# Cross-attention and two expert layers on one core: scores read the transposed input as the host laid it out

## The chip, the cores and the metric

The kernel runs on one core of a Trainium2 chip. A core has five engines with a queue of instructions each: TensorE (PE) multiplies matrices and turns tiles, VectorE (DVE) and ScalarE (ACT) work element by element, GpSimd (POOL) does the same and issues gathers and scatters, SyncE (SP) issues most transfers. They wait for one another through semaphores. The metric is the device time of one execution in microseconds; lower is better. Times shown are medians of several runs.

## What is computed

x is 4 batches of 1024 tokens with 256 features. The reference, cut:

```python
t   = layernorm(x)                          # eps 1e-5, no gamma
q   = (ln(t, ln_gamma) @ Wq)                # normalised a second time, gamma
k,v = split(ctx @ Wkv)                      # 77 context rows per batch, plus one learned null row
att = softmax(mask(q k^T / 8)) v            # 8 heads of 64
a   = tanh(ln(att @ Wo, out_gamma)) + t
m   = moe(a)                                # 8 experts, top 2, capacity 256 per batch, relu
x   = x + tanh(m + a)
x   = x + ffn(layernorm(x))                 # 8 experts, top 2, gelu, plus a shared expert
```

The part of interest is the score q k^T. Since q is linear in the normalised row, the kernel never forms q: it multiplies the row by MQ, a 256x624 matrix per batch, which is Wq times that batch's keys for all 8 heads.

## The kernel before

It is written by hand: each engine has its own program, and semaphores order them. Rows are worked on in pairs of 128-row tiles, 16 pairs in all (NP_), four to a batch. The stretch that matters is the attention stage, the first 262 us or so. After it come 32 tile pairs of the first expert layer, 16 of the shared expert and 39 of the routed second layer, in which TensorE multiplies 128x256 tiles nearly without a gap.

**The opening.** SP loads the context, the key half of Wkv, WqT, the first batch of x (X, all rows of x stay in SBUF), the value half, Wo, the other batches and small parameters. TensorE multiplies the keys (kv_product, L551), folds WqT with the keys into MQ for batch 0 (query_fold, L558), then multiplies the values. ScalarE empties each result: keys into KB (L863, L864), MQ with a scale that carries gamma per row of MQ (gscale, L872), values into VB (L893, L894). VectorE meanwhile takes the mean and variance of each row of batch 0 (L1150) and computes two reciprocal roots with a bit trick and three iterations (rsqrt): r1, which normalises a row, and rsc, the scale of the scores. The remaining folds of the other batches, and of the values with Wo (VW), are spread over the steps 0 to 4 (folds).

**A step** (att_step, one per engine, s from -1 to 17) has pair s in its scores, s-1 in its softmax, s-2 in its product with VW, s-3 in its normalisation and s-4 in the gate of the first expert layer. The order on each engine is fixed:

- ScalarE: the text of pair s+1 (L922, x normalised by bias and scale, into one of two buffers text), the copies of turned probabilities out of PSUM (L942, L943), the copy of the turned activated rows (L912), the exponentials of the first tile (L949, eight heads), the copy of turned text into tT (L970), tanh (L929), the exponentials of the second tile.
- TensorE: turns probabilities (L664), scores of the first tile (L656), turns activated rows (L610), the product with VW (L675), probabilities and scores of the second tile, turns the text of pair s+1 (L610) into bank 0, gate (L639), the second product.
- VectorE: statistics of the attended rows, mask and scale of the scores (L1354) and their maximum (L1360) for each tile; from step 7 on also the choice of experts.
- GpSimd: a reciprocal root by power (L1735), two multiplications of the probabilities, the addition a = tanh + text into one of two buffers act_a (L1748), and from step 10 on scatters of rows (L1754).
- SP: copies text into the row array AR (L385), later copies act_a over it (L388) and to DRAM (L389), fills empty slots (L379), and at the end loads the first experts' weights (L393, L398) and tokens (L403).

AR holds all 4096 rows with 272 columns each: 256 features, weights and the row's number; the scatters send its rows to the experts.

## Time and profile before

| | us |
|---|---|
| median of 3 runs | 1375.48 |
| lowest, highest | 1374.75, 1376.64 |
| profiled execution | 1376.22 |
| its span | 1374.7 |

| engine | busy us | share of the span |
|---|---|---|
| PE | 1309.3 | 95% |
| PE weight loads | 1264.2 | 92% |
| DVE | 899.8 | 65% |
| ACT | 851.6 | 62% |
| POOL | 558.6 | 41% |

Busy time is an average over stages with different limits; the stage that a change touches is read by itself. The views used are the chain of work that ended last, the timeline of one engine, busy times in a chosen stretch, and the list of transfers. In a timeline row the first number is the start and the second the duration, both in us; neighbouring rows of one engine overlap a little, and a bracket tells how long the engine idled before the row and what ended that.

### The profile page before, as it was taken

How to read it: one execution, taken by the hardware profiler on the slowest of the kernel's cores; microseconds unless marked ns; L12 is line 12 of the kernel's file. 1: busy time of each engine (PE TensorE's matmuls, PEld its weight loads, DVE VectorE, ACT ScalarE, POOL GpSimd, SP SyncE). 2: the span in 40 equal slices, each digit the busy share in tenths (PEclk: the TensorE clock that was granted, in tenths of full speed). 3: DMA queues.
4: the chain of work that ended last, by engine and by line, in shares of the span. 5: the costliest groups of instructions: out<-in, count | busy, mean ns of one | idle time of the engine just before them, and what ended most of it. 6: DMA issues, size and time to landing. Idle time of an engine off the chain costs nothing.

```text
span 1374.7 us, 29104 instructions
## 1 busy us (share of the span) xinstructions
PE 1309.3 (95%) x10060; PEld 1264.2 (92%) x10060; DVE 899.8 (65%) x1744; ACT 851.6 (62%) x1892; POOL 558.6 (41%) x487
## 2 busy tenths in 40 slices
PE   7899998799999989999989999799999999999997
PEld 5777877799999989999988999799999999999997
DVE  3555775475555566877686633267788877777884
ACT  5778877334444334444454555388888888888884
POOL 2133467327763325354433077313333333333334
PEclk9999999999999999999988999899999999999999
DMA  9133243456666778786644146367777777777774
GB/s 313 58 123 131 96 139 118 148 156 164 183 174 179 209 220 233 206 224 162 184 162 138 55 165 210 126 208 235 241 231 222 227 223 232 241 241 232 233 225 86
DMA packets 140671, 252.65 MB, mean 184 GB/s; under 512 B 19024, under 2 KB 118592, under 8 KB 126272
## 3 DMA queue, kind: packets, MB, share of 16 engines
q1 hardware_dynamic: 107552, 202.11, 43.0%
q0 software_dynamic: 32608, 49.70, 17.2%
q8 instruction: 34, 0.56, 0.2%
q14 instruction: 29, 0.24, 0.1%
q10 hardware_dynamic: 448, 0.04, 0.0%
HBM read 165.70 MB, written 73.52 MB: 174 GB/s over the span
## 4 chain that ended last, share of the span: by engine, by line
PE 73%; ACT 11%; POOL 6%; DMA 3%; issue 3%; DVE 2%; SPq 1%; POOLq 0%; ACTq 0%; DVEq 0%
PE bank L716 63%; ACT area L949 6%; POOL xs L1754 5%; PE bank L675 3%; PE bank L620 3%; DMA text<-xs 2%; PE bank L757 1%; ACT area L942 1%; ACT text L922 1%; ACT z L929 1%; PE bank L566 1%; PE bank L610 1%; PE bank L664 1%; ACT tT L970 1%; PE bank L656 0%
## 5 line engine op out<-in xcount | busy, mean ns | idle before, releaser
L716 PE MATMUL bank<-x_h,w_h 128*128 128x256 f32 x1392 | 404.8, 291 | 1.6 <-DVE x_l L1318 1.0
L716 PE MATMUL bank<-x_h,w_l 128*128 128x256 f32 x1392 | 397.0, 285 | 0.0
L716 PE MATMUL bank<-x_l,w_h 128*128 128x256 f32 x1392 | 397.0, 285 | 0.0
L716 PE MATMUL bank<-w_h,h_h 128*128 128x256 f32 x1392 | 394.5, 283 | 0.0
L716 PE MATMUL bank<-w_l,h_h 128*128 128x256 f32 x1392 | 393.9, 283 | 0.0
L716 PE MATMUL bank<-w_h,h_l 128*128 128x256 f32 x1392 | 393.9, 283 | 0.0
L1313 DVE TENSOR_TENSOR w_l<-raw,w_h 128x1024 fp32r<-128x1024 f32 x224 | 267.4, 1249 | 19.6 <-ACT w_h L900 19.6
L716 PEld LDWEIGHTS bank<-x_h,w_h 128*128 128x128 f32 x1392 | 270.8, 195 | 2.0 <-DVE x_l L1318 1.2
L716 PEld LDWEIGHTS bank<-x_l,w_h 128*128 128x128 f32 x1392 | 270.7, 194 | 0.0
L716 PEld LDWEIGHTS bank<-x_h,w_l 128*128 128x128 f32 x1392 | 270.1, 194 | 0.0
L716 PEld LDWEIGHTS bank<-w_l,h_h 128*128 128x128 f32 x1392 | 267.2, 192 | 0.0
L716 PEld LDWEIGHTS bank<-w_h,h_h 128*128 128x128 f32 x1392 | 267.2, 192 | 0.0
L716 PEld LDWEIGHTS bank<-w_h,h_l 128*128 128x128 f32 x1392 | 267.2, 192 | 0.0
L1543 DVE TENSOR_TENSOR h_l<-gel,h_h 128x512 fp32r<-128x512 f32 x220 | 148.9, 701 | 125.0 <-ACT h_h L1065 125.0
L900 ACT ACTIVATE w_h<-raw 128x1024 fp32r<-128x1024 f32 x224 | 220.3, 1052 | 5.2 <-DMA raw<-in_W1a 5.2
L1778 POOL DMA_INDIRECT out_rows<-y,meta x78 | 132.4, 1698 | 172.5 <-DVE y L1662 152.6
L1754 POOL DMA_INDIRECT xs<-AR,slots x128 | 131.4, 1026 | 91.4 <-DVE eid L1638 54.9
L1060 ACT ACTIVATE gel<-bank,b1b 128x256 f32<-128x256 f32 x312 | 131.1, 472 | 60.2 <-PE bank L716 56.7
L1778 POOL DMA_INDIRECT acc<-y,meta x64 | 102.2, 1597 | 143.7 <-DVE y L1429 122.9
L906 ACT ACTIVATE x_h<-bank 128x512 fp32r<-128x512 f32 x87 | 52.0, 598 | 167.1 <-PE bank L620 167.0
L1782 POOL DMA_DIRECT2D meta<-xs x71 | 55.5, 782 | 231.5 <-DMA out_rows<-y,meta 116.0
L987 ACT ACTIVATE h_h<-bank 128x512 fp32r<-128x512 f32 x128 | 76.3, 597 | 106.8 <-PE bank L716 106.7
(226 smaller groups left out, 1726.9 us busy)
## 6 DMA issues: line engine op xcount, KB each, us to landing
raw<-in_W1b SPq DMA_DIRECT2D x39, 1024.0 KB
raw<-in_W2b SPq DMA_DIRECT2D x39, 1024.0 KB, 5.1
text<-xs SPq DMA_DIRECT2D x71, 256.0 KB
xs<-fill SPq DMA_DIRECT2D x26, 680.0 KB, 8.0
raw<-in_W1a SPq DMA_DIRECT2D x16, 1024.0 KB
raw<-in_W2a SPq DMA_DIRECT2D x16, 1024.0 KB, 6.0
b2b<-in_b SPq DMA_DIRECT2D x39, 128.0 KB, 4.5
X<-in_x SPq DMA_DIRECT2D x4, 1024.0 KB, 13.0
```

Of the source, the lines that this page charges most:

```text
L620: last = nc.tensor.transpose(bank[0][:, k * R + u * P:k * R + (u + 1) * P], xr[par][:, u, k * P:(k + 1) * P], ident[:])
L716: last = mm(dst, lhs(c, p), rhs(c, q), start=(c == 0 and n == 0), stop=(c == chunks - 1 and n == 2))
L900: A_(w_h[wb][:, q, :], raw[:, q, :], ACT.Copy).then_inc(w_high[q // 2], 1)
L906: A_(x_h[par][:].rearrange("p k r -> p (k r)"), bank[0][:], ACT.Copy).then_inc(xT_ready, 1)
L949: last = A_(head, head, ACT.Exp, bias=smax[par][u][:, h:h + 1], accum_out=ssum[u][:, h:h + 1])
L987: A_(pair_of(h_h, par, j), bank[1 + j][:], ACT.Relu).then_inc(h_ready, 1)
L1060: last = A_(gel[:, j, (c % 2) * R:(c % 2 + 1) * R], bank[1 + j][:, (c % 2) * R:(c % 2 + 1) * R], ACT.Gelu, bias=bias[:, c:c + 1])
L1313: ve.tensor_tensor(w_l[wb][:, q, :], raw[:, q, :], w_h[wb][:, q, :].bitcast(F32), ALU.subtract)\
L1543: ve.tensor_tensor(pair_of(h_l, par, j), gel[:, j, :], pair_of(h_h, par, j).bitcast(F32), ALU.subtract).then_inc(h_low, 1)
L1754: po.indirect_dma_start(dram, bass.IndirectOffsetOnAxis(ap=slot[k][:, j:j + 1], axis=0), AR[:, j, :], None).then_inc(done, 16)
L1778: po.indirect_dma_start(dram, bass.IndirectOffsetOnAxis(ap=meta[par][:, u, E:E + 1].bitcast(I32), axis=0), y[par][:, u, :], None, compute_ ...
L1782: po.dma_start(meta[par][:], dram[ds(t * R, R), D:D + E + 1].rearrange("(h p) d -> p h d", p=P))\
```

## The change

The scores no longer need the text. A normalised row is (x - mean) times a scale, so its product with MQ is the scale times the product of x with a MQ whose columns are free of the mean. The change makes it so, and rearranges what depended on it:

- The host hands over x also transposed (xT). SP loads the first batch's part in four slabs xt0 of 256 KB behind the first batch of x; each further batch's slab (1 MB) is loaded over the part of X whose text has all been written (in steps 2, 6 and 10, after text_ready 4, 8 and 12), and the scores read it there.
- Gamma comes spread over the partitions (gb). VectorE multiplies WqT by it and sums each row, then subtracts the row's mean (q_centred); the query folds wait for that. gscale goes, and MQ is scaled by a constant.
- r1 and rsc come from one power on GpSimd (text_pows) of two sums that VectorE prepares (text_terms). rsc is now the whole scale of a raw row.
- Text is written by ScalarE straight into AR. GpSimd adds tanh to it in place. The buffers text and act_a, their turns, tT and the copies into AR go; the store to DRAM reads AR. xr becomes a buffer of its own, z lies in slabs of xt0.
- Steps run from 0; in step 0 ScalarE writes the text of pairs 0 and 1.

```diff
-            z = [sa(f"z{i}", [P, 2, D]) for i in range(2)]
-            act_a = [sa(f"act_a{i}", [P, 2, D]) for i in range(2)]
-            tT = sa("tT", [P, 2, KC, P])
+            xt0 = sa("xt0", [P, HP // 2, KC, R])
+            z = [xt0[:, i].rearrange("p k n -> p (k n)").rearrange("p (u d) -> p u d", u=2) for i in range(2)]
+            xt = [X[:, b * TPB:(b + 1) * TPB, :].rearrange("p t d -> p (t d)").rearrange("p (k n) -> p k n", k=KC)
+                  for b in range(B - 1)]
...
+            def xt0_load(i):
+                sp.dma_start(xt0[:, i], io["xT"][:, i * R:(i + 1) * R].rearrange("(k p) n -> p k n", p=P)).then_inc(xt0_in[i], 16)
             x_batch(0)
+            xt0_load(0)
             sp.dma_start(wkv[1], wkv_in[:, :, H * DH:2 * H * DH]).then_inc(v_in, 16)
             sp.dma_start(wo[:], io["Wo"].rearrange("(q p) n -> p q n", p=P)).then_inc(o_in_w, 16)
+            for i in range(1, TPB // 2):
+                xt0_load(i)
...
             def copy_step(s, par):
-                if below(s, NP_):
-                    sp.wait_ge(text_ready, s + 1)
-                    sp.dma_start(AR[:, ds(2 * s, 2), 0:D], text[par][:]).then_inc(text_kept[par], 16)
-                if known(s, 3):
+                if s in (HP // 2 - 2, HP - 2, HP + HP // 2 - 2):
+                    b = (s + 2) // 4
+                    sp.wait_ge(text_ready, 4 * b)
+                    sp.dma_start(xt[b - 1], io["xT"][:, b * N:(b + 1) * N].rearrange("(k p) n -> p k n", p=P)).then_inc(xt_in[b - 1], 16)
+                if s >= 3:
                     sp.wait_ge(a_ready, s - 2)
-                    sp.dma_start(AR[:, ds(2 * s - 6, 2), 0:D], act_a[1 - par][:]).then_inc(a_kept[1 - par], 16)
-                    sp.dma_start(rows(acc1, s - 3), act_a[1 - par][:]).then_inc(a_kept[1 - par], 16)
+                    sp.dma_start(rows(acc1, s - 3), AR[:, 2 * s - 6:2 * s - 4, 0:D]).then_inc(a_kept[1 - par], 16)
...
-            pe.wait_ge(q_in, 16)
             for i in range(4):
                 pe.wait_ge(k_ev, NQ if i % 2 else 2)
+                pe.wait_ge(q_centred, NQ if i % 2 else 2)
                 query_fold(0, i, bank[4 + i]).then_inc(m_ps, 1)
...
                     if u == 0:
-                        pe.wait_ge(textT_ready, s + 1)
-                        if s % 4 == 0 and s:
+                        if s < TPB // 2:
+                            pe.wait_ge(xt0_in[s], 16)
+                        elif s % 4 == 0:
+                            pe.wait_ge(xt_in[s // 4 - 1], 16)
                             pe.wait_ge(fold_ev, folds_before_scores(s // 4))
...
-                if s < NP_ - 1:
-                    if s in (9, 13):
-                        pe.wait_ge(rt_taken, (s - 9) // 4 + 1)
-                    pe.wait_ge(text_ready, s + 2)
-                    transposes(bank[0], text[1 - par], textT_ps)
...
-                if i >= 2:
-                    act.wait_ge(textT_ps, i - 1)
-                    act.wait_ge(text_kept[i % 2], 16 * (i // 2))
                 for t in (2 * i, 2 * i + 1):
-                    last = A_(text[i % 2][:, t % 2, :], X[:, t, :], ACT.Identity, bias=ln[:, 0, t:t + 1], scale=ln[:, 1, t:t + 1])
+                    last = A_(AR[:, t, 0:D], X[:, t, :], ACT.Identity, bias=ln[:, 0, t:t + 1], scale=ln[:, 1, t:t + 1])
...
-                if s < NP_ - 1:
-                    act.wait_ge(textT_ps, s + 2)
-                    A_(tT[:].rearrange("p u k n -> p (u k n)"), bank[0][:], ACT.Copy).then_inc(textT_ready, 1)
...
+            v.wait_ge(q_in, 16)
+            v.wait_ge(g_in, 16)
+            for q in range(NQ):
+                last = ve.scalar_tensor_tensor(wqT[:, q, :], wqT[:, q, :], 1.0, gb[:], ALU.mult, ALU.mult,
+                                               accum_out=wqsum[:, q:q + 1])
+            link(last)
+            link(ve.tensor_scalar(wqsum[:], wqsum[:], -1.0 / D, None, ALU.mult))
+            for q in range(NQ):
+                ve.tensor_scalar(wqT[:, q, :], wqT[:, q, :], wqsum[:, q:q + 1], None, ALU.add).then_inc(q_centred, 1)
             batch_stats(0)
             row_stats(0, TPB)
-            text_rsqrt(first_batch)
+            text_terms(first_batch)
...
-                    if s >= 5:
-                        pool.wait_ge(aT_ps, s - 4)
-                        pool.wait_ge(a_kept[1 - par], 32 * ((s - 5) // 2 + 1))
-                    pool.wait_ge(text_kept[1 - par], 16 * ((s - 3) // 2 + 1))
+                    a = AR[:, 2 * s - 6:2 * s - 4, 0:D]
+                    pool.wait_ge(text_ready, s - 2)
                     pool.wait_ge(tanh_ready, s - 2)
-                    po.tensor_tensor(act_a[1 - par][:], z[1 - par][:], AR[:, ds(2 * s - 6, 2), 0:D], ALU.add).then_inc(a_ready, 1)
+                    po.tensor_tensor(a, z[1 - par][:], a, ALU.add).then_inc(a_ready, 1)
```

How it moves instructions, at three places. Brackets name the semaphores that a row waits for; area3 holds scores and probabilities, smax and ssum the maxima and sums.

ScalarE in a middle step, before, from the copy of the second tile's probabilities to the text:

```order
L942 ACTIVATE area3<-bank3 128x512 [waits probT_ps]
L943 ACTIVATE area3<-bank4 128x128
L949 ACTIVATE area3,ssum0<-area3,smax00 128x78 [waits max_ready]
L949 ACTIVATE area3,ssum0<-area3,smax00 128x78 x7
L970 ACTIVATE tT<-bank0 128x512 [waits textT_ps]
L929 ACTIVATE z1<-z1,rstd 128x256 [waits rstd_ready,z_ready]
L929 ACTIVATE z1<-z1,rstd 128x256
L949 ACTIVATE area3,ssum1<-area3,smax01 128x78 [waits max_ready]
L949 ACTIVATE area3,ssum1<-area3,smax01 128x78 x7
L922 ACTIVATE text0<-X,ln 128x256 [waits text_kept0,textT_ps]
L922 ACTIVATE text0<-X,ln 128x256
```

The same place of the change; z lies in xt0 now:

```order
L940 ACTIVATE area3<-bank3 128x512 [waits probT_ps]
L941 ACTIVATE area3<-bank4 128x128
L947 ACTIVATE area3,ssum0<-area3,smax00 128x78 [waits max_ready]
L947 ACTIVATE area3,ssum0<-area3,smax00 128x78 x7
L927 ACTIVATE xt0<-xt0,rstd 128x256 [waits rstd_ready,z_ready]
L927 ACTIVATE xt0<-xt0,rstd 128x256
L947 ACTIVATE area3,ssum1<-area3,smax01 128x78 [waits max_ready]
L947 ACTIVATE area3,ssum1<-area3,smax01 128x78 x7
L920 ACTIVATE AR<-X,ln 128x256 x2
```

The copy into tT is gone, and the text waits for nothing of its own any more.

VectorE at the start of the program, before; RB holds the statistics:

```order
L1116 MEMSET cell_v 128x2
L1165 MEMSET maskb 128x312 [waits dve_self]
L1150 BN_STATS RB<-X 128x6 [waits x_in0,dve_self]
L1150 BN_STATS RB<-X 128x6 x7
L1133 TENSOR_TENSOR ln<-RB 128x8 [waits dve_self]
```

And of the change:

```order
L1157 MEMSET maskb 128x312 [waits dve_self]
L1159 TENSOR_SCALAR maskb<-mask8 128x4x77 [waits mask_in,dve_self]
L1164 SCALAR_TENSOR_TENSOR wqT,wqsum<-wqT,gb 128x256 [waits g_in,q_in,dve_self]
L1164 SCALAR_TENSOR_TENSOR wqT,wqsum<-wqT,gb 128x256 x3
L1167 TENSOR_SCALAR wqsum<-wqsum 128x4 [waits dve_self]
L1169 TENSOR_SCALAR wqT<-wqT,wqsum 128x256 [waits dve_self]
L1169 TENSOR_SCALAR wqT<-wqT,wqsum 128x256 x3
L1145 BN_STATS RB<-X 128x6 [waits x_in0]
```

The mask has moved ahead, and the centring of the query weights stands before the statistics.

TensorE from the last value product to the first scores, before:

```order
L551 MATMUL bank3<-area3 128x308 [waits k_ev]
L551 MATMUL bank3<-area3 128x308
L610 MATMUL bank0<-ident,text0 128x128 [waits m_ev,text_ready,v_ev,consts]
L610 MATMUL bank0<-ident,text0 128x128 x3
L656 MATMUL bank1<-MQ,tT 128x312 [waits textT_ready]
```

And of the change:

```order
L556 MATMUL bank3<-area3 128x308 [waits k_ev]
L556 MATMUL bank3<-area3 128x308
L664 MATMUL bank1<-MQ,xt0 128x312 [waits m_ev,xt0_in0,v_ev,consts]
L664 MATMUL bank1<-MQ,xt0 128x312
L664 MATMUL bank2<-MQ,xt0 128x312 x2
```

The scores stand right behind the value products and wait for MQ, the values and the slab.

## Rows read from the trace of the kernel before

**Rows 1.** The page's chain of work that ended last, by engine.
```profile
PE 73%; ACT 11%; POOL 6%; DMA 3%; issue 3%; DVE 2%; SPq 1%; POOLq 0%; ACTq 0%; DVEq 0%
```
**Rows 2.** One step: stretch, length, then busy us PE, PEld, DVE, ACT, POOL, clock, DMA.
```profile
111.27:123.48 12.21, 11.65 (x63) 9.54 (x63) 6.37 (x19) 9.63 (x43) 4.43 (x5) 1.00 0.54 181
```
**Rows 3.** The chain within that step: start, duration, what.
```profile
111.27 2.42 PE bank L675 x10
...
114.28 0.60 ACT area L942
...
117.78 0.48 ACT tT L970
```
**Rows 4.** Timeline of TensorE in that step.
```profile
116.18 0.60 PE L610 MATMUL bank<-ident,text 128*128 128x128 f32 x4
...
123.48 0.70 PE L675 MATMUL bank<-VW,area 128*128 128x256 f32 x2 [0.56 <-ACT area L943]
```
**Rows 5.** Timelines of VectorE and ScalarE in that step, and ScalarE at the start.
```profile
117.41 0.80 DVE L1360 TENSOR_REDUCE smax<-area 128x8 f32<-128x624 f32 x1
...
118.95 0.36 ACT L949 ACTIVATE area<-area,smax 128x78 f32<-128x78 f32 x1
...
15.42 1.76 ACT L872 ACTIVATE MQ<-bank,gscale 128x312 f32<-128x312 f32 x4
```
**Rows 6.** The chain in the first 24 us.
```profile
2.25 6.01 DMA gcol<-in_ln_g
...
15.55 4.16 PE bank L551 x16
...
20.61 1.10 ACT text L922 x2
...
22.51 0.61 ACT tT L970
```
**Rows 7.** A stretch's busy times (clock third from the end), and four rows of TensorE's timeline.
```profile
24.00:27.00 3.00, 3.00 (x8) 1.97 (x7) 0.00 (x0) 0.09 (x1) 0.00 (x0) 0.57 1.09 379
...
21.85 0.63 PE L610 MATMUL bank<-ident,text 128*128 128x128 f32 x4 [2.15 <-ACT text L922]
23.16 4.04 PE L656 MATMUL bank<-MQ,tT 128*128 128x312 f32 x8 [0.69 <-ACT tT L970]
...
211.09 2.43 PE L675 MATMUL bank<-VW,area 128*128 128x256 f32 x10 [1.50 <-ACT area L943]
...
234.94 4.01 PE L675 MATMUL bank<-VW,area 128*128 128x256 f32 x10 [1.69 <-ACT area L943]
```
**Rows 8.** Transfers up to 110 us: count, KB each, median us from issue to landing.
```profile
ogam<-in_out_g SPq DMA_DIRECT2D x1, 128.0 KB, 8.7
sb<-in_sb SPq DMA_DIRECT2D x1, 128.0 KB, 4.9
mask<-in_mask ACTq DMA_DIRECT2D x1, 38.5 KB, 6.8
```
**Rows 9.** VectorE's lines: durations in ns, least, middle, most.
```profile
L1313 DVE TENSOR_TENSOR w_l<-raw,w_h x224: 1211/1221/3544, 218.0 to 1357.2; 128x1024 fp32r<-128x1024 f32 x112
L1662 DVE TENSOR_SCALAR y<-yb,wv x78: 346/351/356, 919.9 to 1365.7; 128x256 f32<-128x256 f32 x78
```
**Rows 10.** GpSimd's power: busy us and mean ns, then idle before.
```profile
L1735 POOL TENSOR_TENSOR rstd<-var,nhalf 128x2 f32<-128x2 f32 x16 | 11.5, 716 | 22.9 <-DVE var L1331 22.7
```
**Rows 11.** Timelines of SP and TensorE around steps 6 and 8, and the loads of x.
```profile
110.81 1.35 SPq L385 DMA_DIRECT2D AR<-text  x1
...
132.43 2.27 PE L656 MATMUL bank<-MQ,tT 128*128 128x312 f32 x8
...
X<-in_x SPq DMA_DIRECT2D x4, 1024.0 KB, 13.0
```
**Rows 12.** The chain at the end of the attention stage.
```profile
259.42 0.62 SPq L388
...
262.12 8.71 DMA text<-xs
```

More of the change, by code:

```diff
@@ L102, in build @@
         b2b = [sb(f"b2b{i}", [P, D]) for i in range(2)]
-        text = [sb(f"text{i}", [P, 2, D]) for i in range(2)]
-        xr = text
+        xr = [sb(f"xr{i}", [P, 2, D]) for i in range(2)]
         y = [sb(f"y{i}", [P, 2, D]) for i in range(2)]
@@ L170, in build @@
             nullc = sa("nullc", [P, 2])
-            gcol = sa("gcol", [P, KC])
-            gscale = sa("gscale", [P, KC])
+            gb = sa("gb", [P, D])
+            wqsum = sa("wqsum", [P, NQ])
             ogam = sa("ogam", [P, D])
@@ L628, in gate_turn @@
                     pe.wait_ge(fold_ev, FOLDS)
-                transposes(bank[6], act_a[i % 2], aT_ps)
+                transposes(bank[6], AR[:, 2 * i:2 * i + 2, :], aT_ps)
             def gate(i):
@@ L655, in scores @@
                         for k in range(KC):
-                            last = mm(bank[1 + half][:, 0:SK // 2], tT[:, u, k, :],
+                            src = xt0[:, s, k] if s < TPB // 2 else xt[s // 4 - 1][:, k, s % 4 * R:(s % 4 + 1) * R]
+                            last = mm(bank[1 + half][:, 0:SK // 2], src[:, u * P:(u + 1) * P],
                                       MQ[:, s // 4, k, half * SK // 2:(half + 1) * SK // 2],
@@ L708, in att_step @@
                     attend(1)
-            for s in range(-1, NP_ + 2):
+            for s in range(NP_ + 2):
                 att_step(s)
@@ L871, in query_folded @@
                 k, half = i // 2, i % 2
-                return A_(MQ[:, b, k, half * SK // 2:(half + 1) * SK // 2], src[:, 0:SK // 2], ACT.Copy, scale=gscale[:, k:k + 1])
+                return A_(MQ[:, b, k, half * SK // 2:(half + 1) * SK // 2], src[:, 0:SK // 2], ACT.Copy, scale=float(DH) ** -0.5)
             def value_folded(b, c, src):
@@ L954, in att_step @@
                     route_exp(r + 1, RA[:, ROUTED[r][0], :])
-                if s < NP_ - 1:
-                    normed(s + 1)
+                for i in (0, 1) if s == 0 else (s + 1,) if s < NP_ - 1 else ():
+                    normed(i)
                 if Bs:
@@ L977, in att_step @@
                     w_part(0, s - 12, 0)
-            for s in range(-1, NP_ + 2):
+            for s in range(NP_ + 2):
                 att_step(s)
@@ L1399, in att_step @@
                     w_rest(0, s - 14, 0)
[L1401 to L1404 removed]
+            text_shift(1, first_batch)
             v.wait_ge(kv_ps, 2 * NQ)
@@ L1764, in scatter @@
                 if part == 0 and s in (10, 14):
-                    for i in range(2):
-                        pool.wait_ge(a_kept[i], 32 * 2 * (r + 1))
+                    pool.wait_ge(a_ready, 4 * (r + 1))
                     pool.wait_ge(rt_done, r + 1)
@@ L1772, in _, with text_pows @@
             pool.wait_ge(consts, NCONST)
+            def text_pows(n, at):
+                pool.wait_ge(text_var, n)
+                po.tensor_tensor(ln[:, 1:3, at], ln[:, 5:7, at], nhalf[:].unsqueeze(2).broadcast_to([P, 2, at.stop - at.start]),
+                                 ALU.pow).then_inc(text_pow, 1)
+            text_pows(1, slice(0, TPB))
             for s in range(NP_ + 3):
+                if s == 2:
+                    text_pows(2, slice(TPB, NT))
                 att_step(s)
```

54 lines of the change are left out of this document (24 added, 30 removed).

## The prediction

> **What bounds the kernel now.** I read the page's chain first: TensorE holds 73% of the chain that ended last, ScalarE 11% [rows 1]. All code that the diff touches except one buffer name and a few waits works before about 262 us, so I looked only at that stretch. There the load moves from TensorE to a loop between two engines. In one step of the attention loop TensorE is busy 11.65 of 12.21 us and ScalarE 9.63 [rows 2], but no engine's busy time alone gives the 12.21; the chain inside the step does [rows 3]. TensorE starts the first product of the step (L675) at 111.27 and turns probabilities behind it; ScalarE can go on at 114.28, that is 3.01 us later. From there ScalarE works through without a wait until it releases TensorE's next product at 123.48 [rows 4]. So the period is 3.01 us of TensorE and 9.20 us of ScalarE. The reader is to see two things: the copy of the turned text, tT at 117.78, is a link of this chain with 0.48 us, and TensorE idles only 0.56 us per step, so ScalarE's saving is worth something only if TensorE gets shorter as well.
>
> **The change, part by part.**
>
> Text no longer turned. Steps 0 to 14 each lose one copy of tT on ScalarE (0.48 us of chain, rows 3) and four transposes on TensorE. Those transposes have 0.60 us in their row, part of which overlaps their neighbours [rows 4]; four of them without the overlap are some 0.45, four fifths of the 0.56 that five transposes hold in the chain. TensorE's work per step becomes at most 11.65 - 0.45 = 11.2, the loop 12.21 - 0.48 = 11.73, so TensorE still fits, with 0.5 us idle. Next late in the loop is VectorE's maximum: it ends at 117.41 + 0.80 = 118.21, and the second block of exponentials on ScalarE starts at 118.95. Pulled in by 0.48 that is 118.47, still 0.26 us behind the maximum [rows 5]. Nothing takes the place of the copy, by a small margin. 15 x 0.48 = 7.2 us.
>
> The first step. Before, the values are evacuated when text 0 begins at 20.61; after it come its transposes, the copy at 22.51, and the first scores at 23.16 [rows 6, 7]. Now they need only the query fold, the values and the first slab of x transposed; they can start at 20.6, which is 2.5 us. Besides, ScalarE's opening chain begins after gcol lands at 8.26 [rows 6]; that load and the scaling behind it are gone. What is next late there is ScalarE's table load, so I take 0.3 us. The slab is queued behind the first megabyte of x and is a quarter of it; the values' matrices behind it were not waited for, and the 16 products that use them began at once at 15.55. I cost its place in the queue at nothing.
>
> TensorE's clock. The eight score matmuls at 23.16 took 4.04 us, at a granted clock of 0.57 of full in 24 to 27 us, which is the 1.2 GHz level [rows 7]; the same eight take 2.27 us later, at 2.4 GHz [rows 11]. Ahead of the slow ones TensorE had been idle 2.15 us, turned the text, and was idle another 0.69 us. Elsewhere, an idle time of 1.69 us was followed by slow products (4.01 us for ten) and one of 1.50 us was not (2.43 us) [rows 7]. Now TensorE ends its last value product at 19.7 and is wanted at 20.3 to 20.6, an idle time under 1 us. I take the clock as kept: 4.04 - 2.27 = 1.8 us.
>
> Centring the query weights. This is new work on VectorE ahead of the query folds, which now wait for it; behind it stand the statistics of the first batch. No row shows a product with an accumulated sum. It starts when the mask has landed (issued behind gcol at 2.89, + 6.8 = 9.7 us) and gamma, spread over the partitions: two such loads of 128 KB took 4.9 and 8.7 us [rows 8], so from an issue at 2.25 it lands between 7.2 and 11.0. Then come a mask operation and a small one, together some 0.5 (an estimate by the rate in rows 9), four products and four additions. With one SBUF input 128x256 takes 0.35 us; two fp32 inputs take 1.22 us for 1024 elements, or 0.3 to 0.43 for 256 [rows 9]. So 4 x 0.43 + 4 x 0.35 = 3.1, with up to 0.2 more for each read of a sum. The centred weights stand at 13.4 us at best, 15.6 at worst. The folds ended at 15.55 before [rows 6], and ScalarE emptied the four banks from 15.42 on, in 1.76 us [rows 5]. Starting at 13.4 costs nothing, hidden behind ScalarE's evacuations of the keys, while 15.6 makes the first scores up to 0.9 us later. Rows nearest to it speak for the early end; I give back 0.2 us.
>
> The Trainium skill, in "Vector Engine (DVE) Microarchitecture Reference", section 7, says that the form used here for the products runs at half throughput when both sources are fp32 in SBUF. The row with two such inputs is another form and shows 1.19 ns per element, no halving. By the page four products would cost about 1.1 us more, an estimate by doubling 0.3 us each, and the forecast would be 1364 instead of 1363; by the row, nothing.
>
> Statistics on GpSimd. The iterated root, eleven small VectorE operations, and a second such chain for the scale become one power on GpSimd: 0.72 us for two columns, 16 or 48 now [rows 10]; eight to 24 times the columns, so between 0.7 and, in proportion, some 17 us for the second, which no row excludes; for the first, 6 us. Two columns are nearly all a fixed cost, I suppose, so I take under 1.5 us. VectorE starts the first batch's statistics at 13.4 instead of when x landed, and has the scale at about 19, before the scores end at 22.7. The other three batches' power stands ahead of GpSimd's step 2; it delays a scaling of probabilities that TensorE wants a step later, so a step of some 12 us covers it. Nothing, as long as that cover stands; at 6 us the first power would start ScalarE's first text at 24 instead of 20.6, some 3 us lost, which the lower gains in the range hold.
>
> Copies by DMA. Sixteen copies of text and sixteen of the activated rows into the row array go, 8 MB inside SBUF; 4 MB of transposed x come. No engine waited for either on the chain, except at the end: there SP issues the copy of the last rows, their store, two weight loads and only then the tokens, which land 8.71 us later with TensorE waiting [rows 12]. One issue of 0.62 us goes and a quarter megabyte ahead in the queue; 0.62 at least, 1.3 at most (2.75 MB stood in the queue from 259.42 to 270.83, 0.25 of it is 1.0 us). I take 0.7, since the copy would overlap later issues.
>
> Sum: 7.2 + 2.5 + 0.3 + 1.8 - 0.2 + 0.7 = 12.3 us. The profiled execution took 1376.22, so 1363.9; it stands 0.74 above the median of 1375.48, which gives 1363.2 for the median. After 262 us the chain is TensorE's own products, so the earlier start passes through whole.
>
> **Rivals.**
>
> The start is not won. The centring is late (gamma at 11, sums read dearly) by 0.9, and the pause that follows drops the clock anyway, another 1.8. For it: the loads' spread in rows 8, and one fall after only 1.69 us idle. Against it: the folds had slack. The start then gives 1.9 of its 4.4 and the sum is 9.8: 1365.7.
>
> Another wait fills the place of tT. The margin behind VectorE's maximum is 0.26 us; if the maximum comes 0.5 us later than now, a step wins only 0.24: 15 x 0.24 = 3.6 less, sum 8.7, 1366.8. For it: the steps with routing have more VectorE work. Against it: in most steps VectorE waits for TensorE's scores just before the maximum, so it has time to spare.
>
> The gain is larger: TensorE's 0.45 per step counts too wherever folds stand in its order (steps 0 to 4), 2 us, and the tail gives 1.3. Sum 14.9: 1360.6.
>
> Slower: a slab of transposed x comes too late. SP may now load the slab over the old x only when the last text of a batch is written. In the old trace that moment is 110.81, and the first scores that need it are at 132.43 [rows 11], 21.6 us. The four loads of x, of this size, took 13.0 us in the middle, in the traffic of the start. A stall begins at a landing of 21.6 us, and the three slabs lose more than 12.3 together, making the kernel slower than before, from 25.7 us each on; at 30 us each it would be 1363.2 + 25.2 = 1388. For it speaks that fills of empty rows stand before it in the same queue; against it that the loads of x, with others ahead of them, needed 13.0.
>
> No change, because the change doesn't do what it says, would need the chain to be ScalarE's without tT, which rows 3 exclude.
>
> **How the numbers follow.** Forecast 0.66, start not won 0.14, wait in tT's place 0.08, larger 0.06, slower 0.03, nothing left of the gain 0.03. The range holds the forecast, both smaller gains and the larger one: 1359.5 to 1368. A measurement tells about 0.2%, 2.75 us, from no change, so faster 0.94, same 0.03, slower 0.03.
>
> **What would show it.** First scores at 20.3 to 20.9 us with a granted clock of 1.00 behind them, and 2.1 us long; in the middle, steps of 11.7 us with TensorE idle 0.5 before the product; the maximum ending 0.2 to 0.3 us before the exponentials; no wait of TensorE on a slab; the tokens' wait before the third tile shorter by 0.7. I would be wrong if VectorE's maximum or the clock ends a wait in the steps, or if the query folds start after 15 us.

## The result, and the profile after

| | before | changed |
|---|---|---|
| median, us | 1375.48 (5 runs) | 1362.92 (5 runs) |
| lowest, highest | 1374.75, 1377.68 | 1360.01, 1367.70 |
| profiled execution | 1376.22 | 1360.01 |
| its span | 1374.7 | 1358.4 |

The ratio is 0.9902, with a 95% interval of 0.9887 to 0.9917: faster by 1%, 0.3 us under the forecast of 1363.2. The profiled execution is the fastest of its five, so its own gain, 16.3 us of span, is more than the typical one. The changed kernel was therefore run and profiled again later, as e11_changed_again (median 1364.55 us against 1375.92 for the old kernel beside it, 11.4 us less); the table of stages has both.

| stage, by TensorE's landmarks | before | changed | again | forecast of the difference |
|---|---|---|---|---|
| start to first scores | 23.16 | 21.23 | 20.94 | -2.6 |
| to the product of step 4 | 63.70 | 57.87 | 59.53 | -3.7 |
| to the product of step 15 | 136.40 | 131.13 | 131.17 | -5.3 |
| to the product of step 17 | 21.87 | 21.98 | 21.95 | 0 |
| to the third turn of tokens | 25.74 | 23.22 | 23.47 | -0.7 |
| to the end | 1103.83 | 1102.97 | 1104.84 | 0 |
| sum | 1374.7 | 1358.4 | 1361.9 | -12.3 |

The last column splits the 7.2 us of the copies: four lie ahead of step 4's product, with the 1.8 us of the clock, and eleven behind it. By stages the second profile of the changed kernel gives -2.2, -4.2, -5.2, +0.1, -2.3 and +1.0, together -12.8.

**The steps.** The window of one step of the changed kernel (columns as in rows 2: stretch, length, busy us of PE, PEld, DVE, ACT, POOL, clock), which answers to [rows 2]; it is cut 0.03 us longer than the step:

```profile
102.51:114.26 11.75, 11.21 (x59) 9.16 (x59) 6.39 (x19) 9.17 (x42) 4.46 (x5) 1.00 0.71 239
```

The chain inside it, to be laid beside [rows 3]:

```profile
102.54 2.43 PE bank L683 x10
...
105.55 0.60 ACT area L940
...
107.13 1.91 ACT area L947 x11
109.04 0.80 ACT xt L927 x2
109.84 1.43 ACT area L947 x9
111.27 0.09 issue
111.36 1.22 ACT area L947 x7
112.58 0.98 ACT AR L920 x2
113.56 0.48 ACT area L940
114.04 0.17 ACT area L941
```

From 102.54 to 114.26 are 11.72 us. The first part is 3.01 us, to the hundredth what it was; the second is 8.71, which is 9.20 less the 0.48 of the copy. TensorE's timeline shows its product with the idle time before it, and VectorE's and ScalarE's the margin that [rows 5] left open:

```profile
102.54 2.43 PE L683 MATMUL bank<-VW,area 128*128 128x256 f32 x10 [0.51 <-ACT area L941]
...
114.26 1.99 PE L683 MATMUL bank<-VW,area 128*128 128x256 f32 x8 [0.51 <-ACT area L941]
```
```profile
108.68 0.80 DVE L1364 TENSOR_REDUCE smax<-area 128x8 f32<-128x624 f32 x1
```
```profile
109.73 0.35 ACT L947 ACTIVATE area<-area,smax 128x78 f32<-128x78 f32 x1
```

The maximum ends at 109.48 and the exponentials that need it begin 0.25 us later.

The steps with routing, which have more work for VectorE, shrank by as much: from the product of step 12 to that of step 13 are 13.15 us before (184.79 to 197.94) and 12.67 changed (173.21 to 185.88).

**The start.** The chain of the changed kernel up to the first scores, against [rows 6]:

```profile
2.89 7.90 DMA mask<-in_mask
...
10.89 0.33 DVE maskb L1159
...
11.25 1.48 DVE wqT L1164 x8
...
12.76 0.18 DVE wqsum L1167
...
12.96 0.63 DVE wqT L1169 x2
...
13.72 2.36 PE bank L563 x16
16.08 4.15 PE bank L556 x16
20.23 1.00 issue
21.23 2.34 PE bank L664 x8
```

The first column is the start, the second the duration. The chain no longer begins with gamma's column but with the mask, which lands 7.90 us after its issue. The folds (L563) start at 13.72, when two of four query tiles are centred, and end at 16.08, 0.53 us later than before. The 1.00 us of "issue" is not empty: in ScalarE's timeline it is the emptying of the last values, which ends at 21.12.

```profile
20.70 0.42 ACT L895 ACTIVATE area<-bank 64x308 f32<-64x308 f32 x1
21.75 2.07 ACT L920 ACTIVATE AR<-X,ln 128x256 f32<-128x256 f32 x4 [0.62 <-DVE ln L1154]
```

Text now starts at 21.75, after the scores have begun instead of ahead of them. The granted clock is 1.00 while the scores run (21.23 to 23.57). GpSimd's timeline tells what the text waited for:

```profile
18.52 2.93 POOL L1774 TENSOR_TENSOR ln<-ln,nhalf 128x16 f32<-128x16 f32 x1 [8.43 <-DVE ln L1150]
...
51.13 8.01 POOL L1774 TENSOR_TENSOR ln<-ln,nhalf 128x48 f32<-128x48 f32 x1 [12.01 <-DVE ln L1150]
```

**One product of TensorE** (timeline, step 2), where the clock matters; the old kernel's, then the changed one's, then the same kernel again:

```profile
56.82 4.11 PE L675 MATMUL bank<-VW,area 128*128 128x256 f32 x10 [2.40 <-ACT area L943]
```
```profile
51.85 2.42 PE L683 MATMUL bank<-VW,area 128*128 128x256 f32 x10 [2.40 <-ACT area L941]
```
```profile
51.58 4.06 PE L683 MATMUL bank<-VW,area 128*128 128x256 f32 x10 [2.40 <-ACT area L941]
```

The idle time ahead of step 2's product is 2.40 us in all three. In one execution of the changed kernel the product ran at the 2.4 GHz level (2.42 us for ten), in the other at 1.2 GHz (4.06). That is 1.6 us between two executions of the same code.

**The tail**, in the chain, against [rows 12]:

```profile
245.18 1.27 POOL AR L1747
...
246.46 0.37 SPq L396
...
246.87 0.47 SPq L400
...
247.38 0.46 SPq L405
...
248.25 7.13 DMA xr<-xs
```

SP issues one store (L396, 0.37 us) where it had a copy and a store of 0.62 and 0.61. From GpSimd's end at 246.45 to the issue of the tokens pass 1.80 us, instead of 2.72 (259.40 to 262.12); then the tokens land 7.13 us later instead of 8.71.

### The profile page after: what moved, and what is told of

The parts are those of the page before. It is cut to its first block, busy times and chain, and to the rows that moved or that the text cites. A ratio compares the mean times of both kernels' runs of the same rounds, so it can differ in the third digit from the quotient of the medians.

```text
span 1358.4 us, 28858 instructions
## 1 busy us (share of the span) xinstructions
PE 1298.7 (96%) x9996; PEld 1255.3 (92%) x9996; DVE 892.6 (66%) x1709; ACT 842.0 (62%) x1875; POOL 570.9 (42%) x489
## 4 chain that ended last, share of the span: by engine, by line
PE 74%; ACT 10%; POOL 6%; DMA 3%; issue 3%; DVE 2%; SPq 1%; POOLq 0%; ACTq 0%; DVEq 0%
PE bank L719 63%; ACT area L947 6%; POOL xs L1753 5%; PE bank L683 3%; PE bank L625 3%; DMA xr<-xs 1%; PE bank L760 1%; ACT area L940 1%; ACT AR L920 1%; ACT xt L927 1%; PE bank L571 1%; PE bank L615 1%; PE bank L672 1%; DMA mask<-in_mask 1%; PE bank L563 0%
```

## The experiments

Each is an edit of the changed kernel. "The product" is TensorE's product with VW of a step. Ratios are to the old kernel's runs on the same chip; e1, e2, e3 and e5 shared one, e4, e6, e7 and e9 another, the last four a third.

**e1_copy** puts a copy of 128x512 back where tT was, in steps 4 to 14, into a buffer that nobody reads.

```diff
+        dmy = y[1]
...
                 if A:
                     exps(0)
+                if 4 <= s < NP_ - 1:
+                    A_(dmy[:].rearrange("p u d -> p (u d)"), bank[6][:], ACT.Copy)
                 folds(s, 1)
```

> The changed kernel, with one copy of 128x512 from PSUM put back on ScalarE between the first tile's exponentials and tanh, in steps 4 to 14 (11 times); it writes to a buffer that nothing reads. Theory (the loop of TensorE and ScalarE sets the step): steps of 12.2 us instead of 11.72, so 11 x 0.48 = 5.3 us more, with TensorE idle about 1.1 us before the step's first product. Rival (TensorE's transposes were what counted): steps stay at 11.72 and the time within 1 us.

Measured: 1371.9 us, ratio 0.9965 (0.9951 to 0.9978). Its TensorE timeline:

```profile
116.59 2.43 PE L684 MATMUL bank<-VW,area 128*128 128x256 f32 x10 [0.99 <-ACT area L942]
```

A plain step there is 12.20 us (104.39 to 116.59), 0.48 more than without the copy, and all of it is idle time of TensorE: 0.99 instead of 0.51. From the product of step 4 to that of step 15 are 138.04 us instead of 131.13; 11 x 0.48 = 5.3 of the 6.9 are the copies, the rest is a product at 204.18 that took 4.11 us, after 1.94 us idle. The copy of tT was a full link of the loop. The whole is, by the ratios, 8.7 us over the changed kernel and 6.2 over its second set; what goes beyond the 5.3 of the copies lies in this fall of the clock, in first scores at 22.12 and behind the steps.

**e2_turns** puts the four transposes back on TensorE in 13 steps, without a reader.

```diff
                     scores(1)
+                if s < NP_ - 1 and s not in (9, 13):
+                    for k in range(4):
+                        nc.tensor.transpose(bank[0][:, k * P:(k + 1) * P], ident[:], ident[:])
                 folds(s, 1)
```

> The changed kernel, with four 128x128 transposes (of the identity, into a bank that nothing reads then) put back on TensorE where the text was turned, in 13 of the 15 steps. Theory (loop): TensorE's 0.60 us of idle time takes the 0.45 us, steps stay at 11.7 us and the time within 1 us. Rival (TensorE sets the step): 13 x 0.45 = 5.9 us more.

Measured: 1368.56 us, ratio 0.9943 (0.9927 to 0.996). The steps stayed at 11.72 us; the transposes ran in the idle time that had stood before the product, as its timeline shows:

```profile
103.03 2.43 PE L683 MATMUL bank<-VW,area 128*128 128x256 f32 x10
...
107.94 0.60 PE L709 MATMUL bank<-ident 128*128 128x128 f32 x4
...
114.75 2.43 PE L683 MATMUL bank<-VW,area 128*128 128x256 f32 x10
```

Step 13's product came at 186.48 against 185.88, and 0.49 of these 0.60 us are there by the product of step 4 (79.59 against 79.10), in the steps with folds. So in the steps TensorE's saving alone is worth 0.6 us and ScalarE's all the rest. The whole was, by the ratios, 5.6 us longer than the changed kernel for all that (3.2 than its second set of runs), and it lost most of this behind the steps: the product of step 17 took 4.60 us at the lower clock, and the tokens landed 8.73 us after their issue. Why, this run doesn't tell.

**e3_late_scores** makes the first scores wait for the first text once more.

```diff
                     if u == 0:
+                        if s == 0:
+                            pe.wait_ge(text_ready, 1)
                         if s < TPB // 2:
```

> The changed kernel, with the first scores also waiting for the first pair of text, as before the change. They start at about 23 instead of 21.2 us, after 2.6 us of idle TensorE. Theory (an idle time like that lets the clock fall): the eight score matmuls take 4.0 us instead of 2.3, and the attention stage ends 1.6 + 1.8 = 3.4 us later. Rival (the fall had another cause): 2.3 us long, and 1.6 us later at most.

Measured: 1367.97 us, ratio 0.9936 (0.9918 to 0.9953). TensorE:

```profile
23.64 3.16 PE L666 MATMUL bank<-MQ,xt 128*128 128x312 f32 x8 [2.55 <-ACT AR L922]
...
55.97 3.98 PE L685 MATMUL bank<-VW,area 128*128 128x256 f32 x10 [2.40 <-ACT area L943]
```

The scores came 2.41 us later than in the changed kernel and took 3.16 us instead of 2.34, and the sixteen folds behind them 4.53 instead of 3.62; the granted clock was 0.72 from 23.6 to 26.8. Step 13's product stood 5.7 us later: 2.41 + 0.82 + 0.91, and 1.56 of step 2's product at the lower clock. The whole, by the ratios, was 4.7 us over the changed kernel and 2.2 over its second set. At the first scores the clock fell after 2.55 us of idle time, in this one profile, and held after 0.99 or 1.00 us, in all eleven profiles that had it. That fits the theory, but an idle time of about 2.5 us doesn't settle it alone: after 2.40 us, before step 2's product, the clock fell in some profiles and held in others.

**e4_mask_later** moves the mask's arithmetic behind the statistics, so that the centring does not wait for the mask.

```diff
             link(ve.memset(maskb[:], 0.0))
-            v.wait_ge(mask_in, 16)
-            link(ve.tensor_scalar(maskb[:, :, 1:NK], mask8[:].rearrange("p (b n) -> p b n", b=B), FMAX, -FMAX, ALU.mult,
-                                  ALU.add))
...
+            v.wait_ge(mask_in, 16)
+            link(ve.tensor_scalar(maskb[:, :, 1:NK], mask8[:].rearrange("p (b n) -> p b n", b=B), FMAX, -FMAX, ALU.mult,
+                                  ALU.add))
             text_shift(1, first_batch)
```

> The changed kernel, with the mask's arithmetic on VectorE moved from ahead of the centring to behind the first statistics. Theory (centring started late because it stood behind the wait for the mask, landed at 10.8 us, while gamma landed at about 8.6): centring starts at about 8.6 us, the query folds wait for the keys alone and end at 15.2 instead of 16.1, first scores at 20.4 instead of 21.2, so 0.8 us less. Rival (gamma was the last to land, or ScalarE's evacuations set the first scores anyway): first scores within 0.2 us of before.

Measured: 1364.63 us, ratio 0.9909 (0.9893 to 0.9926). TensorE's opening:

```profile
13.09 2.36 PE L563 MATMUL bank<-area,wqT 128*128 128x156 f32 x16 [0.58 <-DVE wqT L1166]
15.71 4.41 PE L556 MATMUL bank<-area 128*128 128x308 f32 x16 [0.26 <-DMA area<-in_Wkv]
```

The folds came 0.63 us earlier, but the first scores only 0.11 (21.12): the value half of Wkv was late by then. The expectation had overlooked it. It had also put the centring at 8.6 us; it began at 10.61, when WqT had landed.

**e5_power_twice** computes the second power twice.

```diff
+        dmy = y[1]
...
-                po.tensor_tensor(ln[:, 1:3, at], ln[:, 5:7, at], nhalf[:].unsqueeze(2).broadcast_to([P, 2, at.stop - at.start]),
-                                 ALU.pow).then_inc(text_pow, 1)
+                for k in range(n):
+                    last = po.tensor_tensor(ln[:, 1:3, at] if k == n - 1 else dmy[:, 0:2, at], ln[:, 5:7, at],
+                                            nhalf[:].unsqueeze(2).broadcast_to([P, 2, at.stop - at.start]), ALU.pow)
+                last.then_inc(text_pow, 1)
```

> The changed kernel, with the second power on GpSimd (128x48, 8.01 us in the profile) done twice, the first into a buffer that nothing reads. Theory (its cover is a step long and nearly used up: the scaling of probabilities behind it ended 0.6 us before TensorE needed it): step 3 starts later by about 8.0 - 0.6 = 7.4 us, the whole by as much, and a second fall of the clock of 1.7 us on top may come. Rival (other slack behind it hides it): within 1 us.

Measured: 1371.41 us, ratio 0.9969 (0.9957 to 0.9981). TensorE's timeline and GpSimd's:

```profile
69.16 1.33 PE L673 MATMUL bank<-ident,area 128*128 128x128 f32 x5 [7.24 <-POOL area L1732]
```
```profile
51.94 8.01 POOL L1776 TENSOR_TENSOR y<-ln,nhalf 128x48 f32<-128x48 f32 x1 [12.01 <-DVE ln L1151]
59.91 8.00 POOL L1776 TENSOR_TENSOR ln<-ln,nhalf 128x48 f32<-128x48 f32 x1
```

The same place in the changed kernel, GpSimd and TensorE:

```profile
59.10 2.42 POOL L1731 TENSOR_TENSOR area<-area,srec 128x624 f32<-128x624 f32 x2
...
60.94 0.71 PE L672 MATMUL bank<-ident,area 128*128 128x128 f32 x5
```

There GpSimd has scaled the first tile at 60.33, 1.23 us after 59.10, and TensorE, busy until then, turns it at 60.94: 0.6 us of room. In this run TensorE idled 7.24 us, and it turned the tile 7.42 us later than the changed kernel, counted from the first scores: the 8.00 added less the 0.6 of room, as the expectation had it. Behind so long an idle time the granted clock was 0.65 (69.16 to 73.22), and the transposes took 1.33 us instead of 0.71. With this fall, from the first scores to step 4's product are 65.82 us, against 57.87, 7.95 more. The power of the three later batches is therefore covered, with 0.6 us to spare. The whole, by the ratios, was 9.2 us over the changed kernel and 6.7 over its second set.

**e6_warm** gives TensorE four matmuls of no use ahead of the products of steps 2 and 16.

```diff
+                if s in (2, NP_):
+                    keep_busy(4)
                 if Bs:
                     attend(0)
```

> The changed kernel, with four extra 128x256 matmuls (eight records, 1.7 us) on TensorE in each of its two idle times before the first products of steps 2 and 16 (2.40 and 1.70 us); nothing reads their result. Theory (the spread between executions comes from the clock falling in some of them after such an idle time): neither product is seen at 4 us; the median falls by 1 to 2 us and the spread gets smaller. Rival (the extra work delays the products, or the clock falls elsewhere): median the same or up to 1 us more.

Measured: 1366.06 us, ratio 0.9917 (0.9901 to 0.9934). Step 2's product had 0.67 us idle before it and took 2.42 us; but the one of step 17, after 2.60 us idle, took 3.65. No gain was seen in the time. That step 2's product held its clock says little, since it did so in five of thirteen profiles without this. And at step 16 a fall cost nothing here: that product took 4.11 us in the changed kernel's first profile and 2.42 in the second, and step 17's product began 10.29 and 10.27 us behind its start.

**e7_tail_copy** stores 256 KB more from the row array before the last weight loads.

```diff
+        junk = nc.dram_tensor("junk", [R, D], F32).ap()
...
+            sp.dma_start(junk[:, :].rearrange("(h p) d -> p h d", p=P), AR[:, NT - 2:NT, 0:D]).then_inc(junk_in, 16)
             w1_load(1, 1, "W1a")
```

> The changed kernel, with one more transfer of 256 KB issued by SP between the last store and the two weight loads, as the copy into the row array stood there before. Theory (the issue and a part of the transfer are on the path of the tokens): the tokens for the third tile pair land 0.6 to 1.3 us later, and so does the whole. Rival: hidden, within 0.2 us at that place.

Measured: 1365.55 us, ratio 0.9917 (0.99 to 0.9933). From the product of step 17 to the third turn of tokens: 24.16 us, 0.9 more than in the changed kernel and 0.7 more than in its second profile. Nearly all is issue: 2.34 us from GpSimd's end at 247.73 to the tokens' issue instead of 1.80. They landed after 7.52 us, against 7.13 and 7.37. So the issue part of the tail's gain is explained, and 256 KB ahead in the queue didn't bring back the 8.71 us.

**e9_copies** lets SP make two copies of 256 KB inside SBUF in each of the steps 1 to 15.

```diff
             def copy_step(s, par):
+                if 1 <= s < NP_:
+                    if s > 1:
+                        sp.wait_ge(junk_in, 32 * (s - 1))
+                    sp.wait_ge(text_ready, s)
+                    for k in range(2):
+                        sp.dma_start(y[k][:], fill[:, :, 0:D]).then_inc(junk_in, 16)
...
+            v.wait_ge(junk_in, 32 * (NP_ - 1))
```

> The changed kernel, with two transfers of 256 KB inside SBUF per step put back on SP's queue in steps 1 to 15 (their target is read by nothing). Theory (nobody on the path waits for that queue in the steps): steps of 11.7 us as they are, attention stage and whole within 1 us. Rival (the copies took time from others: the slabs, the fills or the scatters): more than 2 us more.

Measured: 1366.43 us, ratio 0.9921 (0.9904 to 0.9937). The steps were 11.72 us long with these copies, and from the product of step 4 to that of step 15 are 131.15 us (80.15 to 211.30), against 131.13 without them. The copies were free there.

**e10_opening** is e4_mask_later, with the value half of Wkv and Wo issued ahead of the first slab of transposed x.

```diff
             x_batch(0)
-            xt0_load(0)
             sp.dma_start(wkv[1], wkv_in[:, :, H * DH:2 * H * DH]).then_inc(v_in, 16)
             sp.dma_start(wo[:], io["Wo"].rearrange("(q p) n -> p q n", p=P)).then_inc(o_in_w, 16)
-            for i in range(1, TPB // 2):
+            for i in range(TPB // 2):
                 xt0_load(i)
```

> The mask operation stands behind the statistics, as in e4_mask_later, and SP issues the value half of Wkv and Wo ahead of the first slab of transposed x. In e4 the query folds came 0.63 us earlier (13.09 instead of 13.72), but the value products then waited 0.26 us for the value half and started at 15.71; the first scores came only 0.11 us earlier. Theory (the value half sat behind the slab in the queue): value products at 15.3 to 15.4, straight behind the folds, first scores 5.3 us later, 20.6, some 0.5 us under the changed kernel's on this chip, and the slab, now behind both, lands before 20. Rival (the opening is bound by the queue as a whole, so whatever is moved back becomes late): the scores wait for the slab and start at 21.1 or later, no gain.

Measured: 1362.61 us (1359.6 to 1367.7), ratio 0.9907 (0.9887 to 0.9927). Its chain:

```profile
3.09 12.49 DMA area<-in_Wkv
...
15.62 4.41 PE bank L555 x16
20.04 0.99 issue
21.03 2.34 PE bank L663 x8
```

The value half now lands at 15.58, 12.49 us after its issue, and its place ahead of the slab bought 0.1 us against e4 (15.71). The rival was the nearer one: 2.3 MB stand ahead of this half in the queue, and it lands at about the moment at which the folds end.

**e12_early_scores** adds to it that the first scores wait for three of the four value products to be emptied.

```diff
-            pe.wait_ge(v_ev, NQ)
+            pe.wait_ge(v_ev, NQ - 1)
...
                     scores(0)
+                if s == 0:
+                    pe.wait_ge(v_ev, NQ)
```

> As e10_opening, and the first scores wait for three of the four value products to be emptied by ScalarE, not four: they write to banks 1 and 2 only, and the fourth lies in bank 3. In every profile of a changed kernel TensorE idled 1.00 us between its last value product and the first scores, while ScalarE emptied the fourth (two copies of 0.42 us). Theory: the idle time goes, the first scores start at 19.6 to 19.7, and the whole is 1.0 us under e10_opening and 1.5 us under the changed kernel. Rival: the second block of scores, or the first text, waits for the statistics anyway, which now end at about 21.5; then the later landmarks (products of step 2) stand as in e10_opening.

Measured: 1363.68 us (1360.67 to 1365.23), ratio 0.9907 (0.9893 to 0.9922). TensorE:

```profile
13.91 2.36 PE L562 MATMUL bank<-area,wqT 128*128 128x156 f32 x16 [1.08 <-DVE wqT L1167]
...
20.37 2.34 PE L663 MATMUL bank<-MQ,xt 128*128 128x312 f32 x8
```

The idle time of 1.00 us is gone, as expected, and step 2's product stands at 50.99, 30.62 us behind the scores, as it does in the changed kernel: the microsecond is kept at least so far. But WqT landed 9.3 us after its issue here and 7.5 in e10_opening, so that the centring began at 11.43 instead of 9.64. In the medians the gain doesn't show: the intervals of this run, of e10_opening and of e11_changed_again lie over one another.

**e11_changed_again** is the changed kernel itself.

> The changed kernel itself, once more, as the measure for the others of this set and for how much its own profile varies. Theory (landings of wqT and the mask, and whether the clock falls at the idle time before the product of step 2, differ between executions): first scores between 20.7 and 21.9, steps of 11.72 us, product of step 2 30.6 us after the first scores, warm (2.4 us) or cold (4.0), then end of the attention stage 1 to 2 us later if cold. Rival (the profile of before, where it fell, and the changed one, where it did not, show an effect of the change): no fall at step 2 here either.

Measured: 1364.55 us (1362.01 to 1367.68, 6 runs), ratio 0.992 (0.9904 to 0.9937). Its landmarks are in the table of the result. Step 2's product fell to the lower clock, as it had in the old kernel's profile, so the fall there is neither cured nor caused by the change.

**e8_uncentred** leaves out the product with gamma and the centring, so its scores are those of other weights.

```diff
-                pe.wait_ge(q_centred, NQ if i % 2 else 2)
+                pe.wait_ge(q_in, 16)
...
-            v.wait_ge(g_in, 16)
-            for q in range(NQ):
-                last = ve.scalar_tensor_tensor(wqT[:, q, :], wqT[:, q, :], 1.0, gb[:], ALU.mult, ALU.mult,
-                                               accum_out=wqsum[:, q:q + 1])
-            link(last)
-            link(ve.tensor_scalar(wqsum[:], wqsum[:], -1.0 / D, None, ALU.mult))
-            for q in range(NQ):
-                ve.tensor_scalar(wqT[:, q, :], wqT[:, q, :], wqsum[:, q:q + 1], None, ALU.add).then_inc(q_centred, 1)
```

> Leaves out the centring of the query weights and gamma, so the scores are those of other weights; everything else is as in the changed kernel. It prices the centring. Theory (it delays the folds by what TensorE idles before them, 1.30 us less the wait for the keys): folds at 12.9 to 13.1 as in the kernel before, first scores 0.6 to 0.8 us earlier than in the changed kernel, whole 0.6 us less. Rival (the centring is hidden: the value half lands at 15.6 and sets the first scores, as e4_mask_later suggests): first scores at most 0.2 us earlier, the same time.

Measured: 1362.5 us (1358.89 to 1365.06), ratio 0.9897 (0.9881 to 0.9912). TensorE's opening:

```profile
6.46 7.16 PE L556 MATMUL bank<-area 128*128 128x308 f32 x16 [6.46 <-DMA area<-in_Wkv]
13.46 0.69 PE L563 MATMUL bank<-area,wqT 128*128 128x156 f32 x4
14.57 1.86 PE L563 MATMUL bank<-area,wqT 128*128 128x156 f32 x12 [0.42 <-ACT area L866]
```

The folds followed the keys without a pause, but the keys had begun at 6.46, 0.41 us later than in e11_changed_again, and the first scores came at 21.57, later than in either profile of the changed kernel. The price of the centring, at most the 0.77 to 1.30 us that TensorE idles before the folds there, is less than what the landings of the first megabytes shift from one execution to the next. The two medians can't be told apart.

## Why the prediction was right, point by point

- **The copy of tT, 7.2 us.** Right in place and size: the period was forecast at 11.73 and is 11.72, TensorE's idle time at 0.5 and is 0.51, the maximum's margin at 0.26 and is 0.25. e1_copy gives the 0.48 back step by step, and e2_turns shows that TensorE's half of the saving is only room. It also refutes a sentence of the prediction, that ScalarE's saving is worth something only if TensorE gets shorter as well: with the transposes put back the step still took 11.72 us, since TensorE's 0.56 us of idle time were more than the 0.48 saved. The rival "another wait in tT's place" is refuted, on a margin of a quarter of a microsecond, and in the routing steps too.
- **First scores, 2.5 + 0.3 - 0.2 = 2.6 us.** Measured 1.93 and, the second time, 2.22. The step that was mis-sized is the centring: "I give back 0.2". The folds ended 0.53 us later than before. Its own work was as costed (2.34 us for four products, the small one and the first two additions, 11.25 to 13.59), but it began at 11.25 and not at about 10, since the mask landed at 10.79 where I had it at 9.7 by the old kernel's time of transfer. WqT itself was missing from the list of what the centring waits for: in the second profile it landed 8.3 us after its issue, at 10.3, hardly before the mask, and in e4_mask_later, e10_opening and e12_early_scores it was the last. (The prediction's best and worst, 13.4 and 15.6 us, are 13.3 and 15.4 by its own terms.) Where the landings were early, the forecast came true: in e9_copies, whose opening is the changed kernel's, the mask landed after 6.9 us, the centring began at 10.30, the folds stood straight behind the keys at 12.78 and the first scores at 20.73. The 0.3 us of ScalarE's opening was not there to be had in the changed kernel's two profiles, since the folds wait for VectorE; in e10_opening, where they didn't, the last twelve fold products started at 13.35 instead of 13.69. And the first scores at 20.6 stood on the values' emptying, which moved with the folds.
- **The clock at the first scores, 1.8 us.** 4.04 less 2.34 is 1.70, and e3_late_scores gives it back with the idle time: 0.82 us in the scores and 0.91 in the folds behind them. Not foreseen: the product of step 2 falls or doesn't, behind the same 2.40 us of idle time, which is 1.7 us of the profiled gain. How much of the typical gain it is, if any, one profile of the old kernel can't tell.
- **Products of two fp32 operands.** The rule of the Trainium skill, "Vector Engine (DVE) Microarchitecture Reference", section 7, by which they would run at half throughput, is not borne out here: VectorE's timeline has each at 0.42 us for 128x256, one every 0.35 us, with 0.08 us for reading its sum beside the next one. That is the 0.35 us of the row with one SBUF input in [rows 9], and less than the 0.6 us that the prediction's doubling of 0.3 would give.

```profile
11.60 0.42 DVE L1164 SCALAR_TENSOR_TENSOR wqT<-wqT,gb 128x256 f32<-128x256 f32 x1
```

- **The power on GpSimd, "under 1.5 us".** This was the poorest step: 2.93 and 8.01 us. Nothing was lost, because the cover did stand, as the prediction had said: ScalarE waited 0.62 us for the first, beside the first scores, and what stood behind the second was done 0.6 us before TensorE needed it (e5_power_twice). "Nearly all a fixed cost" was a supposition; 0.72, 2.93 and 8.01 us for 2, 16 and 48 columns grow by some 0.16 us per column.
- **The copies by DMA.** Free in the steps, by e9_copies, as forecast. At the tail I took 0.7 us and it was 2.5 and 2.3: 0.92 us are SP's issues (2.72 to 1.80), and about 1.5 the tokens' landing. The latter stays open: e7_tail_copy's quarter megabyte raised the landing by 0.2 to 0.4 us only, and in e2_turns the tokens took 8.73 us with no such copy ahead of them, while they took 7.1 to 7.5 in the other twelve profiles with the change. With one profile of the old kernel, its 8.71 may be chance, and the tail's gain then as little as the 0.9 us of issues.
- **The slab of transposed x.** The later slabs (1 MB each) landed 6.2 to 7.4 us after their issue in the two profiles, far from the 21.6 at which a stall would begin. No product waited for one.
- **After the attention stage**, "the earlier start passes through whole": 1103.83 us before, 1102.97 and 1104.84 in the two profiles of the same changed code, and 1104.5 to 1106.5 in the eleven experiments, which leave nearly all of it alone. That stretch thus carries an uncertainty of 1 to 2 us that no step of the sum had. Twelve of the thirteen profiles with the change lie above the old kernel's single one, so that the change may cost a microsecond or so there; one old profile can't tell. Against the second profile the start was 0.4 us too high, the stretch to step 4's product 0.5 too low, the tail 1.6 too low and the rest 1.0 too high: 12.3 against 12.8, and 12.6 and 11.4 by the medians of the two sets. The 0.5 is what TensorE's transposes cost in e2_turns up to step 4's product, 0.49: a quarter of the 2 us of the rival "the gain is larger". That the total came within 0.3 us is luck; it is better than its parts.

## What to carry to other kernels

An engine's saving counts only as far as it lies on the loop that sets the period: find the two engines that release one another, add up their parts, and take from them what the change removes; with every part of that chain named, the forecast of the period was right to 0.01 us. Compare the idle time of the other engine with the saving before saying that it must get shorter too: 0.56 us were enough for 0.48. A term that a row shows at another size (a power of two columns) is not to be taken as fixed; ask how much cover it has and keep the far bound. And where TensorE idles 1.7 to 2.6 us before a product, as here, the clock fell in some profiles and held in others: profile both kernels more than once before an effect of 1.7 us is put down to the edit.

## What the runs showed of the hardware that was not expected

- GpSimd's power grows with the columns: 0.72 us for 128x2, 2.93 for 128x16, 8.01 for 128x48, some 0.16 us each on top of about 0.4.
- The same idle time is not always followed by the same clock. Of thirteen profiles with 2.40 us of idle time before step 2's product (the old kernel's and all others but e6_warm), the product took 3.5 to 4.1 us in eight and 2.42 or 2.43 in five.
- Times of the same kernel go with the mean granted clock. The five runs of the changed kernel were 1360.01 us at 0.980, 1361.0 and 1362.92 at 0.979, 1364.62 at 0.978 and 1367.7 at 0.976. In proportion, a clock lower by 0.004 would account for 5.4 of the 7.7 us between the ends, an estimate from 1360 us and from clocks given to 0.001.
- The first transfers of a program differ by microseconds from one execution to the next: WqT landed between 6.1 and 9.5 us after its issue, 6.2 and 8.3 in the two profiles of the changed kernel, and in the eight profiles with the changed kernel's opening the first scores stood between 20.73 and 22.12 us.
